# Query weights and the last output weights loaded in runs of 512 columns instead of 2048

## The chip, the cores and the metric

One Trainium2 chip; the same program runs on all 8 of its cores, each with its own share of the tokens. Nothing is exchanged between the cores, but they load weights at about the same time. The time is that of the slowest core, in microseconds (us) on the device; of several runs the median is given.

A core has five engines that run their own instruction streams and wait for each other by semaphores: TensorE (PE, matmuls; PEld is its loading of weights), VectorE (DVE), ScalarE (ACT), GpSimd (POOL) and SyncE (SP). Transfers are issued by an engine and carried out by 16 DMA engines that all queues of the core share.

## The reference, cut to what matters

```python
# x: (2, 4096, 4096) float32; 32 query heads, 8 key/value heads of 128, window of 1024
q = rope(x @ wq); k = rope(x @ wk); v = x @ wv
scores = q k^T / sqrt(128), causal, the last 1024 positions only
attn = softmax(scores);  out = (attn v) @ wo
x = layernorm(x + out)
# gated low-rank layer: rank of 8, 16, 32 or 64 chosen per token by a gate
y = layernorm(x + x @ W^T + b + lora(x))
```

Each core computes 1024 tokens (own) and for them the keys and values of 2048 (own and the 1024 ahead of them). Matmuls take bfloat16 and sum in float32; the inputs lie in memory as float32, and the DMAs that load them convert them on the way.

## The kernel before, in words

The work goes in stages. First keys and values of all 2048 tokens (up to about 440 us). Then seven query pieces alone. A query piece is the projection of one head for 512 of the 1024 tokens: 32 matmuls of 128 x 512 (line 277). Four query heads share a key head; the pieces of such a group come in the order of `Q_ORDER`, heads 0 and 1 for both halves, then heads 2 and 3.

Then the attention stage, from about 549 to 1370 us. It is a loop over `NS` = 256 scores: 64 units (a key head and 128 query tokens) of 4 heads. A score on TensorE is three matmuls against 1152 keys (lines 291 to 293, in `scores`), between which TensorE does a quarter of the next query piece (`q_mm`, line 277) and a third of the product with the values of two units before (`av`, line 304). So 57 units carry a query piece beside the scores, and the last 7 none. A score then passes these steps:

- VectorE adds the masks and takes the row minimum (lines 523 and 530).
- ScalarE takes the exponential into one of four buffers `p_buf` (line 453). Before it, ScalarE waits until the transposition of four scores earlier, which reads the same buffer, has landed (`s_pt`).
- VectorE scales by the reciprocal of the sum (lines 512 and 505).
- SP issues a DMA transposition of the 128 x 1152 bfloat16 values (line 763, 288 KB), inside the core's own memory; TensorE's product with the values reads its result.

The scores alternate between two areas of PSUM, so score i+2 waits for exponential i (`s_exp`): an exponential that is late stops TensorE.

POOL has two duties in this stage: the rotary steps of each query piece (lines 708 to 716), and the weight loads. A query head's weights are one load of 128 x 4096 values, 2 MB read and 1 MB written, by `load` (lines 636 to 638). Heads 3 to 31 are loaded in the loop over the 64 pieces, each as soon as TensorE has done with the head whose buffer it takes (`s_q`), so they come in pairs, one piece apart; heads 0 to 2 come earlier, from other lines. After the last piece POOL issues three quarters of the first block of output weights `wo`, at scores 232, 236 and 240, and then the first residual (line 719), at score 244. All other loads, the fourth quarter of that block among them, come when the scores are done. Output projection, layer norm, the low-rank layer and the store follow.

Each load goes through POOL's DMA queue (q0 in the profile), each transposition through SP's (q1). What the DMA engines are given is a list of contiguous runs; the profile counts each as a packet. `max_dma_last_dim` is the longest run that a load may have, in bytes of its source. The residual's load (`load_residual`) has no such limit, but its rows are 512 columns each.

Of the kernel before, what the change touches and what calls it, by code (L numbers as in the profile page):

```python
# [27 lines left out]
PC = 4096  # L28
# [17 lines left out]
def piece_of(key):  # L46

    what = key[0]
    if what == "x":
        return {0: 8, 1: 12, 2: 0, 3: 4}[key[1]] + key[2]  # L50
    if what == "wk":
        return key[2] if key[1] == 0 else 8 + key[2]
    if what == "wv":
        return (0 if key[1] == 0 else 8) + 4 * key[2] + key[3]
    if what == "wq":
        return 15 if key[1] == 2 else 8 + (key[1] % 2 if key[1] < 2 else (key[1] + 1) % 2)
    if what == "xr":
        return key[1]
    return (8 if key[1] % 2 == 0 else 12) + key[2]
# [23 lines left out]
def q_piece_of(n):  # L83

    return (n // 8,) + Q_ORDER[n % 8]
# [6 lines left out]
def q_pieces_with(m):  # L92

    return 8 * (m // G) + (3, 4, 7, 8)[m % G]


def build_program():
    nc = bass.Bass("TRN2", target_bir_lowering=False)

    def din(name, shape):  # L100
        return nc.dram_tensor(name, list(shape), F32, kind="ExternalInput").ap()
# [3 lines left out]
    wq_l = din("wq_l", (HQ, 128, DC * 128))  # L105
    wk_l = din("wk_l", (HKV, 128, DC * 128))
    wv_r = din("wv_r", (2, 128, DC * 512))
    wo_r = din("wo_r", (OB, 128, DC * 512))
# [14 lines left out]
    with contextlib.ExitStack() as es:  # L123
# [24 lines left out]
        def piece(i, n=PC, off=0):  # L148
            return RX[:, i * PC + off:i * PC + off + n]
# [26 lines left out]
        def q_raw(n):  # L176
            return piece(10, 512, 2 * OWN + (n % 2) * 1024)

        def q_swap(n):
            return piece(10, 512, 2 * OWN + (n % 2) * 1024 + 512)  # L180

        def q_rot(hk, half, g):
            o = 11 * PC + ((2 * hk + half) % 3) * 2048 + g * 512
            return RX[:, o:o + 512]
# [15 lines left out]
        def sem(name):  # L200
            return E(nc.semaphore(name))

        s_in = [sem("landed%d" % i) for i in range(16)]
# [429 lines left out]


        def gpsimd_program(p):
            def load(key, src):
                i = piece_of(key)
                p.dma_start(out=piece(i), in_=src, max_dma_last_dim=8192).then_inc(s_in[i], 16)  # L638

            def load_x(g, q):  # L640
                load(("x", g, q), x_g[g][:, q * PC:(q + 1) * PC])
# [9 lines left out]
            for ct in range(len(CUTS) - 1):  # L651
                k0, k1 = CUTS[ct], CUTS[ct + 1]
                p.dma_start(out=wk_first[:, :, k0 * 128:k1 * 128],
                            in_=heads[:, 0:4, k0 * 128:k1 * 128]).then_inc(s_cut[ct], 16)
                for g in range(2):
                    x0 = piece_of(("x", g, 0)) * PC
                    p.dma_start(out=RX[:, x0 + k0 * 512:x0 + k1 * 512], in_=x_g[g][:, k0 * 512:k1 * 512],
                                max_dma_last_dim=8192).then_inc(s_cut[ct], 16)
                if ct >= len(CUTS) - 4 and ct < len(CUTS) - 2:
                    load_rope(ct - len(CUTS) + 4)  # L660
            for h in range(4, 8):
                load(("wk", 0, h), wk_l[h])
# [3 lines left out]
            for q in range(4):  # L666
                load(("wv", 0, 0, q), wv_r[0][:, q * PC:(q + 1) * PC])
# [29 lines left out]
            for n in range(64):  # L697
                hk, g, half = q_piece_of(n)
                c = slice(half * 512, (half + 1) * 512)
                for m in range(3, HQ):  # L700
                    if q_pieces_with(m - 2 if m > 4 else m - 3) == n + 1:
                        p.wait_ge(s_q, n + 1)
                        load(("wq", m), wq_l[m])
                raw, swp = q_raw(n), q_swap(n)
                p.wait_ge(s_qev, n + 1)
                if n >= 1:
                    p.wait_ge(s_qrot, n)
                p.tensor_mul(swp[0:64, :], raw[64:128, :], qsin[64:128, c]).then_inc(s_qmul, 1)  # L708
                p.wait_ge(s_qmul, 3 * n + 1)
                p.tensor_mul(swp[64:128, :], raw[0:64, :], qsin[0:64, c]).then_inc(s_qmul, 1)  # L710
                p.wait_ge(s_qmul, 3 * n + 2)
                p.tensor_mul(raw, raw, qcos[:, c]).then_inc(s_qmul, 1)
                p.wait_ge(s_qmul, 3 * n + 3)
                if hk >= 1:
                    p.wait_ge(s_sc, 4 * (8 * hk - 8 + (4 if half else 0)))
                p.tensor_add(q_rot(hk, half, g), raw, swp).then_inc(s_qrot, 1)
# [7 lines left out]
            p.wait_ge(s_q, 64)  # L724
            for q in range(3):
                p.wait_ge(s_sc, G * (58 + q))
                load(("wo", 0, q), wo_r[0][:, q * PC:(q + 1) * PC])
            p.wait_ge(s_sc, G * 61)
            load_residual(0)
            p.wait_ge(s_sc, NS)  # L730
# [55 lines left out]
        @block.gpsimd  # L786
        def _(p):
            gpsimd_program(p)
# [78 lines left out]
```

## Time and profile before

| | us |
|---|---|
| median of 3 runs | 2331.13 |
| lowest, highest | 2326.16, 2344.66 |
| profiled execution | 2325.58 |
| its span, slowest core (core 0) | 2324.0 |
| spans of the 8 cores | 2292.4 to 2324.0 |
| TensorE busy | 2111.5 (91%) |
| VectorE busy | 898.5 (39%) |
| ScalarE busy | 437.9 (19%) |
| POOL busy | 431.1 (19%) |

The span runs from the first to the last instruction of the core. Busy time is summed over the whole span, so a stage that leaves TensorE idle must be looked for in windows. In the names of the rows, `A<-B` is what an instruction writes and reads: RX is the large work area, PS is PSUM, KVD holds keys, values and the attention output. Line numbers (L453) are those of the kernel. A releaser behind `<-` is what ended the idle time before an instruction.

### The profile page before, as it was taken

Reading aid. Unit: us, or ns where it says so; the run is one execution under the profiler, and the core shown is the slowest. Engines: PE = TensorE matmul, PEld = TensorE weight load, DVE = VectorE, ACT = ScalarE, POOL = GpSimd, SP = SyncE. Lnnn points to the kernel's source line nnn. Section 1 sums busy time; section 2 is a strip of 40 time slices with the busy share of each in tenths; the row PEclk is TensorE's granted clock in tenths of the full one; section 3 lists DMA queues with packets and bytes.
Section 4 is the critical chain, followed back from the end, with each engine's and each line's share of the span. In section 5 each row is a group of like instructions: output and inputs, shape, how many; then the busy total and the mean of one; then the engine's idle time right before and its main releaser. Section 6 shows DMA issues by size and latency. Waiting matters only on the chain.

```text
span 2324.0 us, 28837 instructions; the slowest of 8 cores (2292.4 to 2324.0 us)
## 1 busy us (share of the span) xinstructions
PE 2111.5 (91%) x9924; PEld 955.4 (41%) x10120; DVE 898.5 (39%) x2090; ACT 437.9 (19%) x698; POOL 431.1 (19%) x452
## 2 busy tenths in 40 slices
PE   5799999998997888899898579999999899999997
PEld 2344444443443333344343124444444444444443
DVE  0240032004776666777677532121124521122124
ACT  0000000003544444454455420000000000000002
POOL 4000100024443334344344000000000000000000
PEclk8999999999999999999999679999999999999999
DMA  9982994315788878877787976665554314444437
GB/s 146 165 143 34 153 174 75 55 34 89 134 133 114 145 122 143 136 134 132 125 140 130 162 127 102 99 103 100 96 93 74 55 25 77 77 77 76 77 55 289
DMA packets 359854, 256.81 MB, mean 111 GB/s; under 512 B 306840, under 2 KB 321824, under 8 KB 358688
## 3 DMA queue, kind: packets, MB, share of 16 engines
q0 software_dynamic: 55168, 162.62, 43.2%
q1 hardware_dynamic: 304544, 92.34, 21.1%
q8 instruction: 84, 1.38, 0.2%
q14 instruction: 58, 0.48, 0.1%
HBM read 325.24 MB, written 16.78 MB: 147 GB/s over the span
## 4 chain that ended last, share of the span: by engine, by line
PE 77%; DMA 11%; SPq 5%; issue 2%; DVE 2%; ACT 1%; another core or an unknown queue 1%; POOL 0%; DVEq 0%; ACTq 0%; POOLq 0%
PE PS L340 19%; PE PS L382 19%; PE PS L277 13%; PE PS L263 9%; DMA RX<-RX 9%; PE PS L258 7%; SPq L763 5%; PE PS L304 3%; DMA RX<-x_g 2%; PE PS L291 2%; PE PS L292 2%; PE PS L234 1%; ACT RX L453 1%; PE PS L391 1%; DVE RX L505 1%
## 5 line engine op out<-in xcount | busy, mean ns | idle before, releaser
L277 PE MATMUL PS<-RX 128*128 128x512 bf16 x2009 | 491.5, 388 | 4.0 <-ACT KVD L427 1.1
L382 PE MATMUL PS<-RX,KVD 128*128 128x512 bf16 x2003 | 448.3, 379 | 3.1 <-issue 1.1
L340 PE MATMUL PS<-RX,KVD 128*128 128x512 bf16 x2005 | 441.9, 380 | 3.2 <-ACT KVD L440 0.9
L453 ACT ACTIVATE RX<-PS,rowmin 128x1152 bf16<-128x1152 f32 x256 | 312.1, 1219 | 369.5 <-DVE rowmin L530 186.1
L544 DVE TENSOR_TENSOR RX<-PS,RX 128x512 bf16<-128x512 f32 x128 | 88.5, 691 | 667.4 <-PE PS L340 333.8
L277 PEld LDWEIGHTS PS<-RX 128*128 128x128 bf16 x2048 | 201.1, 100 | 247.6 <-issue 31.0
L340 PEld LDWEIGHTS PS<-RX,KVD 128*128 128x128 bf16 x2048 | 200.3, 98 | 243.5 <-issue 4.5
L382 PEld LDWEIGHTS PS<-RX,KVD 128*128 128x128 bf16 x2048 | 199.3, 98 | 240.7
L530 DVE CUSTOM_DVE_ANT_0 PS<-PS,MISC,me 128x896 f32<-128x896 f32 x256 | 294.3, 1150 | 0.7 <-ACT RX L453 0.2
L523 DVE CUSTOM_DVE_ANT_0 PS<-PS,MISC 128x256 f32<-128x256 f32 x256 | 109.1, 426 | 295.5 <-PE PS L293 294.9
L263 PE MATMUL PS<-RX 128*128 128x512 bf16 x1004 | 220.3, 379 | 1.0
L291 PE MATMUL PS<-KVD,RX 128*128 128x512 bf16 x248 | 99.4, 401 | 121.6 <-ACT RX L453 120.1
L505 DVE TENSOR_SCALAR RX<-RX,rcp 128x1152 bf16<-128x1152 bf16 x256 | 195.6, 764 | 0.3
L304 PE MATMUL PS<-RX,KVD 128*128 128x512 bf16 x561 | 167.0, 408 | 11.9 <-DMA RX<-RX 9.1
L258 PE MATMUL PS<-RX 128*128 128x512 bf16 x753 | 165.3, 379 | 1.6 <-DMA RX<-wk_l 0.8
L263 PEld LDWEIGHTS PS<-RX 128*128 128x128 bf16 x1024 | 100.1, 98 | 120.9
L492 DVE TENSOR_TENSOR MISC<-PS,KVD 64x512 bf16<-64x512 f32 x32 | 22.2, 693 | 298.5 <-PE PS L258 197.7
L708 POOL TENSOR_TENSOR RX<-RX 64x512 bf16<-64x512 bf16 x64 | 74.4, 1163 | 292.7 <-ACT RX L435 291.6
L258 PEld LDWEIGHTS PS<-RX 128*128 128x128 bf16 x768 | 75.0, 98 | 91.6 <-issue 1.2
L638 POOL DMA_DIRECT2D RX<-W_r x32 | 23.0, 730 | 464.3 <-PE PS L391 339.8
L292 PE MATMUL PS<-KVD,RX 128*128 128x512 bf16 x250 | 100.8, 403 | 2.4 <-ACT RX L453 2.1
L291 PEld LDWEIGHTS PS<-KVD,RX 128*128 128x128 bf16 x256 | 25.3, 99 | 188.2 <-issue 172.7
(69 smaller groups left out, 1170.6 us busy)
## 6 DMA issues: line engine op xcount, KB each, us to landing
RX<-wq_l POOLq DMA_DIRECT2D x32, 1024.0 KB, 10.5
RX<-wo_r POOLq DMA_DIRECT2D x32, 1024.0 KB, 24.8
RX<-W_r POOLq DMA_DIRECT2D x32, 1024.0 KB, 18.9
RX<-wv_r POOLq DMA_DIRECT2D x16, 1024.0 KB, 25.7
y<-RX SPq DMA_DIRECT2D x8, 2048.0 KB, 6.8
RX<-wk_l POOLq DMA_DIRECT2D x12, 1024.0 KB, 42.4
RX<-x_g POOLq DMA_DIRECT2D x8, 1024.0 KB, 19.9
RX<-x_t POOLq DMA_DIRECT2D x8, 1024.0 KB, 13.7
```

Source lines behind the costliest of these rows:

```text
L258: mm = t.matmul(out, piece(piece_of(("wk", own, i)), 128, kc * 128), RX[:, x0 + kc * 512:x0 + (kc + 1) * 512], start=(kc == 0), stop=(kc = ...
L263: mm = t.matmul(out, RX[:, x0 + kc * 512 + i * 128:x0 + kc * 512 + (i + 1) * 128], RX[:, w0 + kc * 512:w0 + (kc + 1) * 512], start=(kc == ...
L277: mm = t.matmul(bank(q_bank(n)), piece(piece_of(("wq", m)), 128, kc * 128), RX[:, x0:x0 + 512], start=(kc == 0), stop=(kc == DC - 1))
L291: t.matmul(bank(bs), q, k_of(hk, sg * 128, 512), start=True, stop=True)
L292: t.matmul(bank(bs + 1), q, k_of(hk, sg * 128 + 512, 512), start=True, stop=True)
L304: mm = t.matmul(bank(7), v_of(hk, sg + j), pt_buf(u)[:, j * 512:(j + 1) * 512], start=(j == 0), stop=(j == 8))
L340: mm = t.matmul(bank(n % 4), d_of(c, tl), RX[:, w0 + c * 512:w0 + (c + 1) * 512], start=(c == 0), stop=(c == DC - 1))
L382: t.matmul(bank(n % 4), d_of(c, tl), RX[:, w0 + c * 512:w0 + (c + 1) * 512], start=(c == 0), stop=False)
L453: a.activation(p_buf(i), PS[:, bs * 512:bs * 512 + KW], AF.Exp, scale=-1.0, bias=rowmin[:, g:g + 1], accum_out=sums[:, g:g + 1]).then_inc( ...
L505: v.tensor_scalar_mul(p_buf(i), p_buf(i), rcp[:, g:g + 1]).then_inc(s_pn, 1)
L530: v.tensor_tensor_reduce(mid, mid, c_mm[:, sg * 128:sg * 128 + 896], 1.0, me[:, g:g + 1], ALU.add, ALU.min, rowmin[:, g:g + 1]).then_inc(s ...
L763: s.dma_start_transpose(out=dst, in_=p_buf(i)).then_inc(s_pt[g], 16)
```

## The change

The function `load` gets a parameter for the longest run. It stays at 8192 bytes (2048 float32 columns) except for two calls, where it becomes 2048 bytes (512 columns): the query weights of heads 3 to 31, and the three quarters of the output weights' first block that are loaded during the attention stage. What is loaded, where to, when and by which queue stays as it is.

```diff
--- before.py
+++ after.py
@@ -633,9 +633,9 @@
 
 
         def gpsimd_program(p):
-            def load(key, src):
+            def load(key, src, run=8192):
                 i = piece_of(key)
-                p.dma_start(out=piece(i), in_=src, max_dma_last_dim=8192).then_inc(s_in[i], 16)
+                p.dma_start(out=piece(i), in_=src, max_dma_last_dim=run).then_inc(s_in[i], 16)
 
             def load_x(g, q):
                 load(("x", g, q), x_g[g][:, q * PC:(q + 1) * PC])
@@ -700,7 +700,7 @@
                 for m in range(3, HQ):
                     if q_pieces_with(m - 2 if m > 4 else m - 3) == n + 1:
                         p.wait_ge(s_q, n + 1)
-                        load(("wq", m), wq_l[m])
+                        load(("wq", m), wq_l[m], run=2048)
                 raw, swp = q_raw(n), q_swap(n)
                 p.wait_ge(s_qev, n + 1)
                 if n >= 1:
@@ -724,7 +724,7 @@
             p.wait_ge(s_q, 64)
             for q in range(3):
                 p.wait_ge(s_sc, G * (58 + q))
-                load(("wo", 0, q), wo_r[0][:, q * PC:(q + 1) * PC])
+                load(("wo", 0, q), wo_r[0][:, q * PC:(q + 1) * PC], run=2048)
             p.wait_ge(s_sc, G * 61)
             load_residual(0)
             p.wait_ge(s_sc, NS)
```

## Rows read from the trace of the kernel before

**Rows 1.** The page's part 4, the chain of work that ended last, by engine.
```profile
PE 77%; DMA 11%; SPq 5%; issue 2%; DVE 2%; ACT 1%; another core or an unknown queue 1%; POOL 0%; DVEq 0%; ACTq 0%; POOLq 0%
```

**Rows 2.** The list of waits: who waited for whom, total, times, longest (us).
```profile
ACT RX L453 <- DMA RX<-RX: 183.3, 38, 12.0
...
PE PS L291 <- ACT RX L453: 120.1, 46, 9.9
```

**Rows 3.** Windows: stretch, its length, busy us (instructions) by engine, clock, DMA share, GB/s.
```profile
990.00:1010.00 20.00, 19.89 (x98) 9.12 (x98) 17.09 (x49) 12.15 (x19) 8.01 (x9) 1.00 0.62 118
...
600.00:700.00 100.00, 90.21 (x417) 40.30 (x424) 72.83 (x193) 49.42 (x80) 40.24 (x36) 0.97 0.85 138
```

**Rows 4.** The transposition's line 763: issue in ns, first and last start, landing.
```profile
L763 SPq DMA_TRANSPOSE RX<-RX x256: 1242/1297/10647, 549.0 to 1363.4; - x128
...
DMA to landing us min/median/max: 3.2/3.3/16.4
```

**Rows 5.** Timeline of POOL near 1009 us: start, length, what, idle before it.
```profile
1008.88 0.76 POOL L638 DMA_DIRECT2D RX<-wq_l  x1 [5.28 <-PE PS L277]
```

**Rows 6.** Timeline of ScalarE near 1020 us.
```profile
1019.74 1.22 ACT L453 ACTIVATE RX<-PS,rowmin 128x1152 bf16<-128x1152 f32 x1 [4.45 <-DMA RX<-RX]
```

**Rows 7.** DMA queues from 1023 to 1028 us: packets, MB, share of 16 engines.
```profile
q0 software_dynamic: 205, 0.84, 94.9%
q1 hardware_dynamic: 193, 0.05, 10.4%
```

**Rows 8.** DMA queues from 1326 to 1331 us.
```profile
q0 software_dynamic: 760, 0.78, 91.9%
q1 hardware_dynamic: 756, 0.19, 30.5%
```

**Rows 9.** Timeline of POOL, the last loads beside transpositions.
```profile
1280.14 0.76 POOL L638 DMA_DIRECT2D RX<-wo_r  x1 [2.89 <-PE PS L293]
...
1295.18 0.71 POOL L638 DMA_DIRECT2D RX<-wo_r  x1 [14.29 <-PE PS L293]
...
1308.36 0.71 POOL L638 DMA_DIRECT2D RX<-wo_r  x1 [12.46 <-PE PS L293]
...
1322.08 0.90 POOL L719 DMA_DIRECT2D RX<-x_t  x1 [13.01 <-PE PS L293]
```

**Rows 10.** Timeline of ScalarE, the exponentials that these loads stop.
```profile
1292.06 1.22 ACT L453 ACTIVATE RX<-PS,rowmin 128x1152 bf16<-128x1152 f32 x1 [6.42 <-DMA RX<-RX]
...
1305.23 1.22 ACT L453 ACTIVATE RX<-PS,rowmin 128x1152 bf16<-128x1152 f32 x1 [5.03 <-DMA RX<-RX]
...
1318.59 1.22 ACT L453 ACTIVATE RX<-PS,rowmin 128x1152 bf16<-128x1152 f32 x1 [5.21 <-DMA RX<-RX]
...
1332.87 1.22 ACT L453 ACTIVATE RX<-PS,rowmin 128x1152 bf16<-128x1152 f32 x1 [6.13 <-DMA RX<-RX]
```

**Rows 11.** DMA queues, 1310.1 to 1316.8, 1323.8 to 1332, 1332 to 1335 us.
```profile
q0 software_dynamic: 269, 1.05, 89.2%
...
q0 software_dynamic: 1037, 1.05, 82.6%
q1 hardware_dynamic: 1150, 0.29, 26.2%
...
q1 hardware_dynamic: 3186, 0.80, 125.9%
```

**Rows 12.** Lines 638 (500 to 1240 us) and 719: issue ns, landing us.
```profile
L638 POOL DMA_DIRECT2D RX<-wq_l x29: 759/759/859, 515.0 to 1221.9; - x29
...
DMA to landing us min/median/max: 9.2/10.5/16.3
...
L719 POOL DMA_DIRECT2D RX<-x_t x1: 902/902/902, 1322.1 to 1322.1; - x1
...
DMA to landing us min/median/max: 10.5/10.5/10.5
```

**Rows 13.** Timeline of TensorE, the first use of head 22's weights.
```profile
1022.39 0.81 PE L277 MATMUL PS<-RX 128*128 128x512 bf16 x3
```

## The prediction

> **What bounds the kernel now.** I read the chain that ended last first: TensorE 77%, DMA 11%, SP's queue 5% [rows 1]. So the bound is TensorE, but a sixth of the chain hangs on transfers. The list of waits says which: ScalarE's exponential (line 453) waits 183.3 us in 38 times for the DMA transposition, and TensorE then stands 120.1 us at the score matmul (line 291) for that exponential [rows 2]. The windows say where. Between two weight loads TensorE is busy 19.89 of 20 us; a stretch of 100 us that holds several loads has 90.21 us busy [rows 3]. Without a load in flight the attention stage is bound by TensorE, and each load costs it a gap.
>
> How a gap comes about: a transposition is issued by SP (line 763) in about 1.3 us and lands after 3.3 us as a rule, but up to 10.6 us and 16.4 us are seen [rows 4]. Exponential i needs the buffer that transposition i-4 reads out into, so a transposition that lands some 5 us late stops it. In one example POOL issues a weight load at 1008.88 us [rows 5], and the exponential that it stops starts at 1019.74 us after 4.45 us of waiting, 10.86 us behind the issue [rows 6].
>
> **How the two queues share.** In a stretch in which a weight load in the long runs and a transposition are both being served, the load's queue (q0) moved 205 packets of 4 KB and the transposition's queue (q1) 193 packets of 256 B in 5 us [rows 7]. They alternate packet by packet. A load has 256 data packets, a transposition 128 x 1152 x 2 bytes, that is 1152 packets; while the load lasts, at most some 256 of these pass, and the rest has to wait for its end.
>
> **The change, part by part.** It cuts the same bytes into 1024 packets of 1 KB. The loads concerned are 29 of query weights (heads 3 to 31) and 3 of output weights. The first two query loads (heads 3 and 4) go out from 515.0 us on, ahead of the first transposition at 549.0 us [rows 4, 12]: nothing for them to disturb, costed at nothing. That leaves 27 + 3 = 30.
>
> The kernel of before holds the very thing: the residual's load at line 719 writes runs of 512 columns (each row piece is 512 columns), and its first one falls between the last transpositions, behind three output-weight loads in the long runs.
> - Sharing. There q0 moved 760 packets of 1 KB and q1 756 of 256 B in 5 us [rows 8]: again one for one. The transposition now advances at 151 a us where it did 39 with the long runs.
> - Length of the load. All of the short-run load lies in a window of 8.2 us, with 1150 transposition packets beside it; a long-run one in a window of 6.7 us [rows 11]. So a load gets 1.5 us longer at most. Behind a load, transpositions run at 3186 packets in 3 us, about 1060 a us [rows 11].
> - What comes of the two. A transposition caught whole needs 1152 turns and the load only has 1024. So it still ends only when the load does. Long run: 6.7 us, plus (1152 - 256)/1060 = 0.85 us, gives 7.5 us from the load's first packet. Short run: 8.2 us and 0.1 us more, gives 8.3 us. What is saved behind the load (0.85 to 0.1 us) is given back by the load's own length, and 0.8 us a load is lost by this sum.
> - The same from end to end, which is what I go by. Long runs: issue at 1280.14, 1295.18 and 1308.36 us [rows 9], the stopped exponential starts at 1292.06, 1305.23 and 1318.59 us [rows 10]: 11.92, 10.05 and 10.23 us, mean 10.73. Short run: issue at 1322.08, exponential at 1332.87 us [rows 9, 10]: 10.79 us. Difference +0.06 us a load, times 30 = +2 us. By the waits themselves, 6.13 us against a mean of (6.42 + 5.03 + 5.21)/3 = 5.55 us [rows 10], it would be +0.58 us, or +17 us in all; that is the dearer reading of the same rows, and a wait also depends on when the engine came free, so I take the first.
> - Where a transposition is caught half done, or a load is slow, packets in turns of a quarter the size do help: what is left of it passes at 151 a us instead of 39. The row for this is the longest wait, 12.0 us, against (183.3 - 12.0)/37 = 4.6 us for the others in the mean [rows 2]: 7.4 us of excess. I take back half, -4 us; the ends are 0 and -7.
> - POOL. Line 638 takes 759 ns an issue, and line 719, with four times the runs, 902 ns [rows 12]: +0.15 us, 32 times, 5 us on POOL. The rotary steps behind it start that much later. Their reader is the score matmul of the next key head, several pieces away, and TensorE waits for POOL in no row; costed at nothing. If that cover were gone it would be the 5 us.
> - TensorE and the weights. Head 22's load is issued at 1008.88 us [rows 5] and first used at 1022.39 us [rows 13], 13.5 us later; query loads land after 10.5 us in the median [rows 12], the short-run one also after 10.5 us [rows 12]. Up to 1.5 us longer leaves 1.5 us of margin: costed at nothing, but it is the next thing to be late.
>
> What is added per descriptor can be read from elsewhere too. The Trainium skill ("DMA: Bandwidth & Descriptors", section "Why small descriptors are slow (HBM only)") names a fixed cost of about 3 cycles a packet beside one cycle for each 32 bytes. That speaks against this change: an estimate by that page is 4 x 35 = 140 cycles for what took 131, 7% more, about 0.5 us on a load of 6.7 us and 15 us over 30 loads, which would put the sum near 2342 us. The rows give a longer load than that, and no longer wait by the end-to-end reading.
>
> **Sum.** +2 - 4 = -2 us on the profiled execution of 2325.6 us. The median of the three runs stands 5.5 us above it, so the median to expect is 2331.1 - 2 = 2329 us.
>
> **Rivals.**
> - Faster. The transposition gets through before the load ends, because in this stage it is mostly caught part done, or because loads in the query stage are lengthened less than the residual's. Price: the tail behind the load, 0.85 us, is saved while the load gets no longer: 30 x 0.85 = 26 us, plus the 7 us of the longest wait: 2298 us. For it: TensorE is otherwise full, so every microsecond counts, and waits spread from 4.45 to 12.0 us, so not every load catches a transposition alike. Against: 1152 is more than 1024, and the example at 1332.87 us shows no gain. In the extreme, all of TensorE's 120.1 us [rows 2] would go, 2211 us; this needs the queues to share by time and not by count, which rows 8 speak against. Together 20%.
> - Slower. The longer load is on the path in full: DMA engines are the only server, and four times the packets cost them 1.5 us more a load at most, 30 times: +45 us, 2376 us; with the 0.8 us by which the two sums from the load's first packet differ, +24 us, 2355 us. The place is the wait of line 453 for the DMA. It decides when the short-run load takes over 9 us from first to last packet, since the whole transposition then ends behind 9 us instead of 7.5 to 8.5. For it: the 6.13 us. Against: 10.79 us from end to end. 15%.
> - The change does nothing: the limit is in another unit than the name suggests, so that the packets stay as they are. A load of 4096 columns in float32 is 16 KB a partition, and it shows two packets a partition with the limit 8192; bytes fit, so 2048 should give eight. 3%, and it gives 2331 us.
>
> **How the numbers follow.** Forecast 62%, faster 20%, slower 15%, nothing 3%. I take 1% of the time, 23 us, as what a measurement of this kernel can tell from no change: faster is below 2308 us, slower above 2354 us. The forecast and the idle change lie within: same 0.65. The range goes from 2300 us, in the near part of the faster case, to 2355 us, which takes in the reading by the waits (+17 us) and the smaller price of the longer load; about 1 in 10 is left out on each side.
>
> **What would show it.** Right: q0 with about 24,600 packets more than before, 32 x 768; query loads of 1024 packets that land after 10 to 12 us; ScalarE's wait at line 453 for the DMA still 160 to 200 us in some 35 times; the gap between issue and exponential still 10 to 11.5 us; TensorE's 120 us at line 291 within 15; longest wait below 9 us. Wrong on the faster side: those waits under 140 us, or many transpositions that end before their load does. Wrong on the slower side: loads over 9 us, or TensorE waiting at line 277 for a query load.

## The result, and the profile after

The changed kernel takes 2306.5 us (median of 14 runs) against 2328.2 us for the kernel before (14 runs); the ratio is 0.9908, with a 95% interval of 0.9881 to 0.9935. So it is 0.9% faster, 21 us. (Medians here are over all runs; ratios leave out runs in which one half of the chip was disturbed, so in some experiments a median and its ratio don't match.) The profiled execution took 2307.3 us, and its slowest core was core 4.

First the page: queues over the whole span (packets, MB, share of 16 engines), and the query loads from issue to landing.

```profile
q0 software_dynamic: 79744, 162.62, 42.1%
...
RX<-wq_l POOLq DMA_DIRECT2D x32, 1024.0 KB, 10.8
```

The change did what it says: 24,576 packets more for the same bytes, that is 32 x 768. By the two pages a query load lands after 10.8 us instead of 10.5 us (median).

The list of waits, core 4 (total, times, longest), answers to [rows 2], which are core 0's:

```profile
ACT RX L453 <- DMA RX<-RX: 158.0, 33, 7.0
...
PE PS L291 <- ACT RX L453: 104.6, 45, 6.0
```

One core against another is a rough comparison, so I read the same line on all eight cores of both executions. Summed waits of line 453 for the DMA are 166.6 us a core before and 155.3 us after; the longest, averaged over the cores, 10.0 us and 6.9 us. The stage from the first to the last transposition is 802.7 us before and 787.7 us after, 15 us less. The number of waits stays at 37 a core, so the mean wait moves little, 4.45 to 4.15 us. What has gone are the long ones.

TensorE shows it more plainly. Its waits at line 291 for line 453, all of them over the eight cores of one execution, divided by eight: those of over 6 us add up to 15.2 us a core before (16 waits on the eight cores) and 3.2 us after (4 waits); those of up to 6 us to 95.2 us before and 97.0 us after. So the usual stops cost what they did, and 12 us of the 15 are long stops that are gone. Another 4 us are in TensorE's busy time in this stage, 682.6 us before and 678.6 us after, at a granted clock of 0.936 and 0.943 (means of the cores; 1 is 2.4 GHz, 0.5 is 1.2 GHz).

This is a long one in the kernel before, on core 0: the queues between 705 and 711 us, and the load and the transpositions behind it.

```profile
q0 software_dynamic: 74, 0.30, 116.4%
q1 hardware_dynamic: 151, 0.04, 10.8%
```
```profile
DMA to landing us min/median/max: 16.3/16.3/16.3
```
```profile
L763 SPq DMA_TRANSPOSE RX<-RX x3: 1297/6452/10647, 695.6 to 703.6; - x3
```

In 6 us the load moved 74 packets of 4 KB, where [rows 7] had 205 in 5 us. A share of 116.4% of 16 engines for 6 us over 74 packets is 1.5 us a packet; in [rows 7] it is 0.37 us. The load landed 16.3 us after its issue, SP was held 10.6 us at an issue, line 453 waited 12.0 us, and TensorE behind it:

```profile
720.15 0.59 PE L291 MATMUL PS<-KVD,RX 128*128 128x512 bf16 x1 [9.93 <-ACT RX L453]
```

The nearest thing in the changed kernel is a load that core 0 issued at 1095.8 us: its queues from 1098 to 1104 us, its landing, the waits of line 453 behind it, and TensorE's.

```profile
q0 software_dynamic: 588, 0.60, 92.3%
q1 hardware_dynamic: 820, 0.21, 53.6%
```
```profile
DMA to landing us min/median/max: 14.4/14.4/14.4
```
```profile
1107.42 1.22 ACT L453 ACTIVATE RX<-PS,rowmin 128x1152 bf16<-128x1152 f32 x1 [4.93 <-DMA RX<-RX]
...
1111.15 1.22 ACT L453 ACTIVATE RX<-PS,rowmin 128x1152 bf16<-128x1152 f32 x1 [2.41 <-DMA RX<-RX]
```
```profile
1108.88 0.38 PE L291 MATMUL PS<-KVD,RX 128*128 128x512 bf16 x1 [3.17 <-ACT RX L453]
```

This load is slow too, 14.4 us. But in these 6 us the transpositions had 820 packets, and the exponentials wait 4.9 and 2.4 us instead of 12, and TensorE 3.2 us instead of 9.9.

### The profile page after: what moved, and what is told of

The parts are those of the page before. It is cut to its first block, busy times and chain, and to the rows that moved or that the text cites. A ratio compares the mean times of both kernels' runs of the same rounds, so it can differ in the third digit from the quotient of the medians.

```text
span 2305.6 us, 29033 instructions; the slowest of 8 cores (2284.5 to 2305.6 us)
## 1 busy us (share of the span) xinstructions
PE 2122.6 (92%) x10120; PEld 955.7 (41%) x10120; DVE 904.7 (39%) x2090; ACT 437.6 (19%) x698; POOL 435.8 (19%) x452
## 4 chain that ended last, share of the span: by engine, by line
PE 79%; DMA 13%; issue 2%; DVE 2%; SPq 1%; ACT 1%; POOL 0%; another core or an unknown queue 0%; DVEq 0%; ACTq 0%; POOLq 0%
PE PS L382 19%; PE PS L340 19%; PE PS L277 14%; DMA RX<-RX 11%; PE PS L263 10%; PE PS L258 7%; PE PS L304 3%; PE PS L291 2%; DMA RX<-x_g 2%; PE PS L292 2%; PE PS L234 1%; SPq L763 1%; DVE RX L505 1%; PE PS L391 1%; ACT RX L453 1%
## 5 line engine op out<-in xcount | busy, mean ns | idle before, releaser
L277 PE MATMUL PS<-RX 128*128 128x512 bf16 x2048 | 492.7, 387 | 1.5 <-ACT KVD L427 1.0
L263 PE MATMUL PS<-RX 128*128 128x512 bf16 x1024 | 221.3, 380 | 0.0
L505 DVE TENSOR_SCALAR RX<-RX,rcp 128x1152 bf16<-128x1152 bf16 x256 | 201.8, 788 | 0.3
L291 PE MATMUL PS<-KVD,RX 128*128 128x512 bf16 x256 | 102.1, 399 | 106.4 <-ACT RX L453 104.6
L258 PE MATMUL PS<-RX 128*128 128x512 bf16 x768 | 166.1, 380 | 0.2 <-DMA RX<-wk_l 0.2
L292 PE MATMUL PS<-KVD,RX 128*128 128x512 bf16 x256 | 103.7, 405 | 0.0
L234 PE MATMUL PS<-RX 128*128 128x512 bf16 x256 | 67.9, 431 | 38.0 <-DMA RX<-x_g 38.0
## 6 DMA issues: line engine op xcount, KB each, us to landing
RX<-wq_l POOLq DMA_DIRECT2D x32, 1024.0 KB, 10.8
RX<-W_r POOLq DMA_DIRECT2D x32, 1024.0 KB, 14.4
```

The costliest lines, as they stand in the source:

```text
L258: mm = t.matmul(out, piece(piece_of(("wk", own, i)), 128, kc * 128), RX[:, x0 + kc * 512:x0 + (kc + 1) * 512], start=(kc == 0), stop=(kc = ...
L263: mm = t.matmul(out, RX[:, x0 + kc * 512 + i * 128:x0 + kc * 512 + (i + 1) * 128], RX[:, w0 + kc * 512:w0 + (kc + 1) * 512], start=(kc == ...
L277: mm = t.matmul(bank(q_bank(n)), piece(piece_of(("wq", m)), 128, kc * 128), RX[:, x0:x0 + 512], start=(kc == 0), stop=(kc == DC - 1))
L291: t.matmul(bank(bs), q, k_of(hk, sg * 128, 512), start=True, stop=True)
L292: t.matmul(bank(bs + 1), q, k_of(hk, sg * 128 + 512, 512), start=True, stop=True)
L505: v.tensor_scalar_mul(p_buf(i), p_buf(i), rcp[:, g:g + 1]).then_inc(s_pn, 1)
```

## The experiments

Counted from the packets of the traces, a long-run load takes 7.2 us from its first to its last packet as a rule, but over all cores of the kernel before 15 of 241 take 9 to 15 us. I call these slow loads. The measure is made for long runs. In the changed kernel a load takes 8.1 us as a rule, and 41 of 240 take over 9 us; but the longest takes 11.9 us, where 7 of the long-run loads took over 12 (up to 14.8 us). So short runs don't make fewer loads pass 9 us, they cut off the worst. Every load of a core has one landing time in the trace, so the largest landing on a core shows whether it had a slow one. The table gives, for each profiled execution, over the eight cores: the mean of the summed waits of line 453 for the DMA, the longest such wait on any core, and the query loads' landing (median of the cores' medians, and the largest).

| kernel | ratio (95%) | waits | longest | landing |
|---|---|---|---|---|
| before | 1 | 166.6 | 12.0 | 10.0, 17.6 |
| changed | 0.9908 (0.9881 to 0.9935) | 155.3 | 7.6 | 10.7, 14.4 |
| changed, again | 0.9938 (0.9903 to 0.9972) | 153.9 | 8.2 | 10.8, 13.9 |
| runs of 1024 columns | 0.9986 (0.9954 to 1.0019) | 155.6 | 12.4 | 10.1, 18.1 |
| runs of 256 columns | 0.9969 (0.9936 to 1.0003) | 172.2 | 8.4 | 12.5, 15.8 |
| output weights only | 1.0069 (1.0027 to 1.0112) | 160.5 | 13.3 | 9.9, 19.4 |
| the same, again | 0.9985 (0.9947 to 1.0024) | 165.7 | 12.6 | 9.9, 18.4 |
| query weights only | 0.9874 (0.9826 to 0.9922) | 145.7 | 7.3 | 10.6, 14.4 |
| later issue, long runs | 1.0007 (0.9956 to 1.0058) | 150.6 | 8.5 | 9.4, 12.1 |
| later issue, short runs | 1.0063 (1.0015 to 1.0111) | 166.1 | 8.4 | 10.4, 12.9 |

### The changed kernel again

No edit.

> The changed kernel once more, on the same chip as the next three. Theory A (turns): the two DMA queues alternate packet by packet; the usual stop of the exponential is as long as before, because 1024 turns are too few for the 1152 packets of a transposition, and the gain of about 1% comes from the few weight loads that took 10 to 15 us in the long runs (15 of 241 over all cores) and no longer do. So: ratio 0.985 to 0.997, longest load under 12.5 us, longest wait of line 453 for the DMA 6 to 8 us, its sum 145 to 170 us. Theory B (chance): the difference is the spread between executions; the ratio then comes out at 0.997 to 1.003.

Measured 0.9938 (0.9903 to 0.9972), five rounds. The interval leaves out 1, so the gain is real by this second measurement too, and it lies within the range of theory A, whose ceiling of 8 us for the longest wait was passed by a little (8.2 us). TensorE's waits of over 6 us at line 291 add up to 1.7 us a core.

### Other run lengths

```diff
-                        load(("wq", m), wq_l[m], run=2048)
+                        load(("wq", m), wq_l[m], run=1024)     # other kernel: run=4096
...
-                load(("wo", 0, q), wo_r[0][:, q * PC:(q + 1) * PC], run=2048)
+                load(("wo", 0, q), wo_r[0][:, q * PC:(q + 1) * PC], run=1024)
```

> Runs of 256 columns: 2048 packets of 512 B a load. Theory A (turns): now a transposition has its 1152 turns before the load ends. From 96 ns for 1 KB and 324 ns for 4 KB, about 58 ns for 512 B, so 72 packets an engine in turn with 58 + 18 ns take 5.5 us instead of 8; the load lasts 9.5 to 11 us. Waits of line 453 for the DMA fall to 70 to 120 us in sum, transpositions end 2 to 4 us ahead of their load, time 2260 to 2290 us, ratio 0.970 to 0.985. Theory C (only the size of what one packet holds up matters, and that is small enough at 1 KB): nothing more is gained, ratio 0.988 to 0.995, or it is lost again because loads get longer, 0.995 to 1.01.

Measured 0.9969 (0.9936 to 1.0003): the 2 to 3% of theory A are not there, and the ratio is in the second range of theory C, lost again because loads get longer. The waits on core 6, its slowest (2341.2 us, of which a part belongs to its granted clock, 0.948 against 0.965 to 0.970 on four other cores):

```profile
ACT RX L453 <- DMA RX<-RX: 182.0, 50, 6.8
...
PE PS L304 <- DMA RX<-RX: 16.2, 4, 7.2
```

Half of the theory holds. The packets show that of the transpositions that had 1000 or more of their 1152 packets left when the load began, 77 in 100 now end ahead of the load, where none did before. But they end no earlier: 8.8 us behind the load's first packet in the mean, against 8.6 us before. Their own first packet moves some 3.4 us behind the load's in both kernels, and the load now needs 9.3 us in the mean. A second transposition is then caught in its remainder: 50 waits here, and 46 a core in the mean instead of 37, none of them long. TensorE gains at line 291 (97.3 us a core instead of 110.4) and pays at line 304, where it waits for transpositions (9.3 us instead of 0.9), and in busy time (686.2 us instead of 682.6, at a granted clock of 0.930 instead of 0.936). The time from a transposition's issue to its last packet, for the worst one at each load, is 9.7 us in the mean, no better than the 9.5 us before. This is what "ends only when the load does" misses: ending one transposition sooner is worth nothing where the next is stopped instead.

> Runs of 1024 columns: 512 packets of 2 KB a load. Theory A (turns, and rare slow loads): the usual wait is as with the other two sizes, 4.3 to 4.8 us; some slow loads remain, longest 10 to 13 us; ratio 0.993 to 1.0, sum of waits 155 to 180 us. Theory C (every wait scales with the size of a packet): a steady gain between the two, ratio 0.994 to 0.997 with the usual wait shorter than with 2048 columns by a third of what 512 columns bring.

Measured 0.9986 (0.9954 to 1.0019), within the range of theory A; the interval takes in theory C's 0.994 to 0.997 in part. Neither theory had the waits: 4.2 us in the mean, as short as with 512 columns (4.15 us) and under the 4.3 us at which theory A began, and with the same sum, 155.6 us. On core 7 (longest wait of all in this kernel):

```profile
ACT RX L453 <- DMA RX<-RX: 157.9, 36, 12.4
```

and the largest landing there is 18.1 us. With packets of 2 KB the slow loads still exist (18 of 240 over 9 us, up to 14.3 us), and TensorE's waits of over 6 us at line 291 add up to 12.9 us a core, nearly as before. So the sum of line 453's waits doesn't tell these kernels apart, and the long waits do. The steady price and the rare one go opposite ways with the run length, and of the four sizes tried 512 columns has the lowest ratio.

### Which of the two groups of loads

```diff
-                        load(("wq", m), wq_l[m], run=2048)
+                        load(("wq", m), wq_l[m])
```

> Only the three output-weight loads in runs of 512 columns, the query weights in the long ones. Theory A: 3 of 30 loads, and none of the slow ones was seen there, so less than 2 us: ratio 0.998 to 1.002. Rival: the last units, where VectorE and the transpositions leave less slack, are where the gain was; then ratio 0.99 to 0.995.

Measured 1.0069 (1.0027 to 1.0112), which neither theory had. The trace doesn't show the three loads as slow. Its slowest core is core 2, 2332.7 us, while core 3 took 2280.7 us; on core 2 four query loads were slow and together 28 us over the usual:

```profile
ACT RX L453 <- DMA RX<-RX: 184.2, 35, 12.8
PE PS L291 <- ACT RX L453: 131.1, 47, 11.1
```

So I ran it again, with the counterpart.

> The kernel with only the three output-weight loads in short runs once more, since its first ratio of 1.0069 fitted no theory while its trace looked like the one of the kernel before (12.8 us longest wait on the slowest core, four slow loads there). Theory A4 (the number of slow loads on the slowest core is chance, and three loads carry nothing): 0.996 to 1.004. Rival (short runs in the last units cost something): again over 1.004.

Measured 0.9985 (0.9947 to 1.0024), within theory A4.

> Only the query loads in short runs, the three output-weight loads in long ones. Theory A4: the whole gain of the change sits in the query loads, 0.988 to 0.997, longest waits of line 453 for the DMA 6 to 8 us on all cores. Rival: if the output-weight loads cost in short runs, this one beats the changed kernel, under 0.988.

Measured 0.9874 (0.9826 to 0.9922). So the query loads alone bring all of the gain. The value lies just under the 0.988 at which the rival begins, and the interval takes in both sides of it: whether short runs in the output-weight loads cost a little stays open. Its slowest core, 7, has no long wait:

```profile
ACT RX L453 <- DMA RX<-RX: 145.6, 33, 7.3
```

The two ratios of the output-weight kernel lie further apart than their intervals allow; I can't say why (each is against the kernel before as run beside it, and the two pairs ran on different chips), and it is a warning for every difference of half a per cent here.

### How much of the gain the slow loads are

The three executions with query loads in long runs at their first place (before, output weights only twice) give 24 cores. For each I took the stage from the first to the last transposition, and the time by which its loads over 9 us exceed the usual 7.2 us. A straight line through the 24 is 788.8 us plus 1.23 times this excess (correlation 0.72); the excess is 10.3 us in the mean and up to 27.7 us, and two cores without a slow load have 793.9 and 776.8 us. The three executions with short query runs have stages of 787.7, 785.6 and 780.7 us in the mean of their cores. So by this line the long-run kernel without slow loads would be where the short-run ones are, within a few microseconds: the slow loads account for some 13 us a core of the 15 to 20 us gained, and for more on the slowest core. This is a correlation. TensorE's own waits, which need no line, give the same size: those of over 6 us at line 291 are 15.2, 24.7 and 18.7 us a core in the three executions with long runs and 3.2, 1.7 and 1.7 us in those with short ones. Of the 16 in the kernel before, 13 come within 22 us of the start of a slow load.

### A load moved against the transpositions

What makes a load slow? I counted, from the packets, how much of a transposition is being moved from 0.5 us ahead of a load's first packet to 1 us behind it. In the kernel before, 10 of 241 loads began with 600 or more such packets; they took 10.7 us in the mean, 6 of them over 9 us. The other 231 took 7.4 us, 9 of them over 9 us. In the first kernel with output weights only it is 6 loads, all slow, 14.0 us in the mean, against 10 slow loads of 213. A load that begins in the full flow of a transposition is thus mostly slow, but 9 of the 15 slow loads of the kernel before began otherwise. Short runs don't keep such a start from costing something: in the changed kernel 16 loads began in full flow and took 9.5 us in the mean, against 8.1 us for the others. To test it, the issue was moved behind the first rotary step, in both kernels; by the traces it then comes 1.5 to 6 us later, not 1.3 to 3.5 us as expected:

```diff
-                for m in range(3, HQ):
-                    if q_pieces_with(m - 2 if m > 4 else m - 3) == n + 1:
-                        p.wait_ge(s_q, n + 1)
-                        load(("wq", m), wq_l[m])
...
                 p.tensor_mul(swp[0:64, :], raw[64:128, :], qsin[64:128, c]).then_inc(s_qmul, 1)
+                for m in range(3, HQ):
+                    if q_pieces_with(m - 2 if m > 4 else m - 3) == n + 1:
+                        p.wait_ge(s_q, n + 1)
+                        load(("wq", m), wq_l[m])
```

> The kernel before (long runs), but POOL issues the query weights of heads 3 to 31 behind the first rotary step instead of ahead of it, 1.3 to 3.5 us later. Theory A2 (a slow load needs two things: runs of 2048 columns, and a transposition in full flow when the load's first packets come; in the traces so far 12 of 16 such loads took 9 to 16 us, against 10 of 237 others or fewer in each of two kernels): moving the load against the transpositions changes how many loads start in such a moment. The time follows the number of slow loads on the slowest core, 5 to 6 us each; ratio 0.985 to 1.03, and packets of such loads last 3 to 6 us. Theory B2 (slow loads are due to the memory that other cores also read, and have nothing to do with the transpositions): their number stays at 15 +- 6 over the eight cores and the moment of the start doesn't matter; ratio 0.997 to 1.003 but for a cost of the later load under 3 us.

> The same move of the issue in the changed kernel (runs of 512 columns). Theory A2: no packet can hold a queue up for 3 us, so also where a load starts into a transposition it lasts under 12.5 us; ratio to the kernel before 0.985 to 0.998, whatever the shifted long-run kernel does. Theory B2: both shifted kernels move alike.

Measured: long runs 1.0007 (0.9956 to 1.0058), short runs 1.0063 (1.0015 to 1.0111). In the long-run one no load of 240 began in full flow, and none was slow, the longest took 8.3 us. By theory B2 there should have been 15 +- 6: that theory falls, as far as one execution of eight cores can show it. The queries' landing on the core with the largest one, core 0, and the waits on core 6, which has the longest one:

```profile
DMA to landing us min/median/max: 9.1/9.5/12.1
```
```profile
ACT RX L453 <- DMA RX<-RX: 156.1, 32, 8.5
```

The same core with short runs:

```profile
ACT RX L453 <- DMA RX<-RX: 166.5, 33, 8.3
PE PS L291 <- ACT RX L453: 119.3, 48, 6.5
```

This pair is what the prediction would have needed: it shows the price of short runs without the slow loads. Loads last 8.3 instead of 7.1 us, landing goes from 9.4 to 10.4 us, the waits rise from 150.6 to 166.1 us a core, and the stage from 800.5 to 815.6 us: 15 us slower by the traces of one execution each, 0.6% by the two ratios, whose intervals overlap. My forecast for the short one (under 0.998 whatever happens) was wrong. At the first place this price isn't seen (788.8 us by the line, against 780.7 to 787.7 us), so it depends on where a load begins among the transpositions. And the later issue costs something of its own: without any slow load the stage is 800.5 us, 12 us over the line's 788.8 us. The traces say where it goes, though not by what mechanism. TensorE's waits of over 6 us at line 291 fall from 15.2 to 2.4 us a core, but the shorter ones rise from 95.2 to 102.1 us, and its busy time from 682.6 to 687.2 us, at a granted clock of 0.931 instead of 0.936. So the intervention took away the slow loads and not the time: by itself it doesn't show that the slow loads are the gain, and that reading rests on TensorE's waits and on the line above.

### What all these loads cost

```diff
-                        load(("wq", m), wq_l[m])
+                        i = piece_of(("wq", m))
+                        p.dma_start(out=piece(i, 16), in_=wq_l[m][:, 0:16]).then_inc(s_in[i], 16)
```

This kernel leaves out nearly all of the query weights, so its output is wrong and it serves as a measure only.

> Query heads 3 to 31 load only 16 of their 4096 columns, and the projection works on what lies in the buffer: this leaves the transfer out and keeps every wait and issue. It gives what all these loads cost. Theory A: 27 loads of 4.6 us of waiting of ScalarE, of which some 3.5 us reach TensorE, so 2220 to 2245 us, ratio 0.953 to 0.965, and line 453 waits under 40 us for the DMA. If only the slow loads cost anything: 2300 to 2310 us.

Measured 0.9581 (0.9532 to 0.9630), from two executions: 97 us. By its slowest core, 6:

```profile
ACT RX L453 <- DMA RX<-RX: 23.2, 5, 7.1
...
PE PS L291 <- ACT RX L453: 34.9, 20, 6.5
```

What is left are the three output-weight loads and the residual. The change recovered 21 us of these 97; the rest is mostly the usual stop, which it leaves as it is, and the clock that goes with it: TensorE is busy 656.5 us in the stage instead of 682.6, at a granted clock of 0.961 instead of 0.936.

### Loads spread over the scores

```diff
+            def load_wq(m, q):
+                i = piece_of(("wq", m))
+                p.dma_start(out=piece(i, 1024, q * 1024), in_=wq_l[m][:, q * 1024:(q + 1) * 1024],
+                            max_dma_last_dim=4096).then_inc(s_wq[i - 8][q], 16)
...
+                if n < QLEAD - 1:
+                    when = [(n + 1, 0)] * 4
+                elif n % 2 == 0:
+                    when = [(n, 2) if n >= QLEAD else (n + 1, 0), (n + 1, 0), (n + 1, 2), (n + 1, 3)]
+                else:
+                    when = [(n + 1, 0), (n + 1, 2), (n + 1, 3), (n + 2, 0)]
...
+                for k in (2, 3):
+                    for m, q in plan.pop((n, k), []):
+                        p.wait_ge(s_sc, 4 * (n - QLEAD) + k + 1)
+                        load_wq(m, q)
```

Here (n, k) is the moment when k quarters of query piece n are done. A quarter of a head's weights is loaded as soon as the piece before has gone past it, and TensorE waits for each quarter by its own semaphore.

> Each query head's load (heads 3 to 31) and each of the three output-weight loads is cut into four loads of 1024 columns of their own (runs of 1024 columns, 128 packets of 2 KB, about 1.5 us of service), issued at different scores, as soon as their quarter of the buffer is free, with a semaphore for each quarter. Theory A: a transposition is never behind more than some 1.5 to 2 us of load, less than its slack of about 4 us, so most waits of line 453 go: sum under 60 us, ratio 0.955 to 0.975. Rival: the DMA engines are simply short of capacity in the units with loads, so spreading inside three of four units gives back only a part: sum of waits 90 to 130 us, ratio 0.975 to 0.99. A third possibility: quarters land late and TensorE waits at line 277; ratio over 1.

Measured 0.9585 (0.9552 to 0.9617), 2231.7 us: as fast as the kernel that leaves the loads out, within the intervals, and some 3% faster than the changed one (0.9585/0.9908 = 0.967). Two windows on its slowest core, 5 (columns as in [rows 3]), and its waits (line 453 is line 458 here, line 291 is 296, line 304 is 309):

```profile
600.00:700.00 100.00, 99.07 (x485) 44.80 (x484) 76.28 (x220) 56.41 (x91) 55.29 (x57) 1.00 1.05 159
...
800.00:900.00 100.00, 99.98 (x490) 45.24 (x488) 78.45 (x222) 57.33 (x93) 54.62 (x55) 1.00 1.03 158
```
```profile
ACT RX L458 <- DMA RX<-RX: 77.6, 34, 7.7
...
PE PS L296 <- ACT RX L458: 37.5, 25, 4.0
```

TensorE is busy 99 of 100 us with the same bytes in flight, where [rows 3] had 90.2; the granted clock is 1.00 instead of 0.97, its upper level of 2.4 GHz all through. The waits of ScalarE that remain (77.6 us, more than the 60 I expected) are short enough for the work queued on TensorE to cover: it waits 37.5 us, near the 34.9 us without any loads. Over the cores the stage is 708.4 us instead of 802.7, 94 us less. TensorE's waits are 70 us of that (114.0 to 43.9 us), and its busy time 24 us (682.6 to 658.3 us), as the granted clock goes from 0.936 to 0.964: a gap costs more than its own length.

The control issues the same four quarter loads back to back, where the one load was.

> The control for the spread kernel: the same four loads of 1024 columns for each load, with the same semaphores, but all four issued back to back at the place of the one load. Theory A3 (what a load costs is how long the transpositions stand behind one uninterrupted stretch of it): the transpositions meet the same stretch of 1 MB, so the time is that of the kernel before and of the one with runs of 1024 columns, ratio 0.990 to 1.003, sum of waits of line 453 for the DMA 140 to 180 us. Rival (the gain of the spread kernel came from smaller loads, or from TensorE waiting by quarters): ratio 0.96 to 0.98.

Measured 1.0032 (0.9982 to 1.0083). Its waits on core 4, its slowest:

```profile
ACT RX L458 <- DMA RX<-RX: 186.4, 37, 10.7
PE PS L296 <- ACT RX L458: 125.8, 46, 8.6
```

(The sum is over the 180 us expected; the mean of the cores, 163.0 us, isn't.) So neither smaller loads nor waiting by quarters bring anything; the spacing brings it all. The ratio lies at the upper end of theory A3's range, and the rival's 0.96 to 0.98 is excluded.

> The spread kernel with runs of 512 columns instead of 1024 (512-column runs are what the change brought). Theory A3: short runs make a load last longer (8.3 against 7.1 us in the traces without slow loads) and their gain was only in the slow loads, which a quarter load hardly can become; so equal or slower than the spread kernel, ratio to the kernel before 0.957 to 0.970. Rival (short runs are good in themselves because they let a transposition through): faster than the spread kernel by over 3 us, ratio under 0.957.

Measured 0.9574 (0.9513 to 0.9636), no different from the spread kernel with runs of 1024 columns. The quarters don't always stay apart: in some 105 of 840 stretches of the first spread kernel and 147 of 750 of this one, two were served in one go. With the loads spread so, the ratios don't tell the two run lengths apart. By one trace of each, the waits of line 453 are 76 us a core with 1024 columns and 88 us with 512, and the stage 708.4 and 712.0 us; a small price of the shorter runs is thus neither shown nor excluded.

## Why the prediction was right and where it was not

The time of 2306.5 us lies in the range of 2300 to 2355 us, and the move of 0.9% in the case "within 1%", which had 0.65. The point, 2329 us, was 22 us too high, and the direction came out as the faster rival had it. By its steps:

- **The queues alternate, so the usual stop stays.** The result held: TensorE's waits of up to 6 us at line 291 are 95.2 us before and 97.0 us after, the mean wait of line 453 went from 4.45 to 4.15 us, the count stayed at 37, and the worst transposition at each load takes 9.3 us from issue to last packet where it took 9.5 us. The reason given, 1152 turns against 1024, is not what decides: the transposition's first packet moves some 3.4 us behind the load's, so it never had the load's whole length to itself. The runs of 256 columns show the same: with 2048 turns 77 in 100 get through ahead of the load, and nothing is gained.
- **A load gets up to 1.5 us longer, and costs +0.06 us end to end.** The length held (0.8 us by all loads of the two traces, 1.2 us in the pair without slow loads). The end-to-end price held at the place where the loads are issued: the line without slow loads and the short-run kernels differ by 1 to 8 us, with the sign of a gain. It is no constant, though: with the later issue the pair gives 815.6 - 800.5 = 15 us for the stage, 0.5 us for each of 30 loads, which is the dearer reading of the same rows (+17 us). The Trainium skill's fixed cost a packet ("DMA: Bandwidth & Descriptors", "Why small descriptors are slow (HBM only)") gives 7%, 0.5 us a load, by the estimate; the length measured in the later-issue pair is 1.2 us or 17% more, and of that rule's 15 us over all the result shows nothing.
- **Slow loads and transpositions caught half done, -4 us, ends 0 and -7.** This is the step that failed. The kind of gain was named, and its size was taken from the longest wait of one core. The traces of all eight cores held 15 slow loads, up to three on a core, and the kernel's time is that of the slowest core, where they gather. By the line through the cores the term is 1.23 x 8.7 = 11 us for the mean core of the kernel before (its cores' excess is 8.7 us) and 18 us for the one with the most (15.0 us), instead of 4. TensorE's waits of over 6 us give 12 us for the mean core (15.2 to 3.2 us). What was missed is a term's size, by a factor of three to four, because one core was read and not eight.
- **POOL, the heads 3 and 4, the weights' margin: nothing.** Held for POOL (its issue takes 0.94 us) and for TensorE, which has no wait at line 277 for a load in the changed kernel.
- **The faster rival** gave 2298 us, for reasons that were partly these (the longest waits) and partly not (a transposition through before its load). **The slower rival**, the longer load on the path in full, is seen only in the later-issue pair, at 15 us instead of 24 or 45. Its sign did come: 41 of 240 loads of the changed kernel take over 9 us, without the cost that it was to announce. **That the change does nothing** is excluded by the packets.
- **The signs named ahead.** Waits of 160 to 200 us: 158.0 on the slowest core, just under. Longest wait below 9 us: 7.0. TensorE's wait at line 291 within 15 of 120 us: 104.6, just outside. Transpositions that end ahead of their load, the sign of the faster rival: 16 in 100 of those caught with 1000 or more packets left, none before.

What stays open is why a long-run load in the full flow of a transposition is served so slowly (packets of up to 5.8 us, against up to 2.6 us with 1 KB): the traces show that it happens, how often it goes together, that the later issue removes it, and that short runs make it smaller (9.5 us against 8.1 us). The slow loads that began otherwise have no cause here.

## What to carry to other kernels

Two streams on the same DMA engines moved packets in equal numbers here (205 to 193 and 760 to 756 in 5 us), so a smaller packet size changed who went first and not when both were done; ask how long the small, urgent stream stands behind one uninterrupted stretch of the large one, and space that stretch out in time. Here the cutting of packets brought 0.9%, through rare events, and the spacing of the same bytes 4.2%. A rare event must be counted on all cores, since the slowest one sets the time, and by the wait of the engine that bounds the kernel: the sum of line 453's waits is the same with 1024 and with 512 columns, and TensorE's long waits are not.

## What was not expected of the hardware

A load of 1 MB beside transpositions takes 7.2 us or, in 15 of 241 cases, 9 to 15 us, and the moment at which it starts against the other queue's burst has a part in it: 6 of the 10 that began in full flow were slow, 9 of the other 231, and none of 240 when issued 1.5 to 6 us later. One packet of 4 KB then took up to 5.8 us. And the DMA engines carried weights and transpositions at 158 GB/s with TensorE 99% busy once the loads were spread, against 138 GB/s in the same 100 us before, so in this stage it wasn't their capacity that held TensorE up.
